# TensorE's order within a sub-step: probabilities times values ahead of the scores, in a fused attention and expert block

### Which function is being tuned?

```python
h = _layernorm(x) * (1 + ca) + sa
q, k, v = proj_chunk(Wq, bq), proj_chunk(Wk, bk), proj_chunk(Wv, bv)   # segments of 128
out = _attn(q, k, v)
kd, vd = k[..., dil_idx, :], v[..., dil_idx, :]                        # every fourth token
for off in (1, 2):
    for sign in (-1, 1):
        ...
        out = out + where(valid, _attn(q, kd[:, nc], vd[:, nc]) * 0.25, 0.0)
x = x + ga * (out @ Wo + bo)
h = _layernorm(x) * (1 + cb) + sb
# 8 experts of rank 64, the best 2 by softmaxed gate logits: silu(h Wu) * (h Wv), then Wo
x = x + gb * ffn(h)
```

### Which lines change?

In each sub-step TensorE issues the probabilities times values, and the transposition back, ahead of both scores. In sub-step 4 the transposed maxima come ahead of the projection to values. In sub-step 9 the transposed maxima stay behind the scores, and so become the sub-step's last work. ScalarE makes `own_copy` in the odd sub-step before, and evacuates the maxima of sub-step 9 behind the exponential. VectorE normalises in even sub-steps. The work itself is the same.

```diff
 # TensorE
+                    if t == 4 and on(p):
+                        maxima_transposed(p, 1)
                     if t == 4 and on(p + 3):
                         project_v(p + 3)
-                    if t == 4 and on(p):
-                        maxima_transposed(p, 1)
...
                         experts_up(p - 1, (t - 12) // 2, t % 2)
-                    if on(p):
-                        scores_for_exp(p, u, t)
-                    if on(p + 1):
-                        scores_for_max(p + 1, (u + 1) % RING, t)
-                    if t == 9 and on(p + 1):
-                        maxima_transposed(p + 1, 0)
                     if t >= 2 and on(p):
                         probs_times_v(p, u, t - 2)
...
                     if t >= 4 and t % 2 == 0 and on(p):
                         own_transposed(p, (t - 4) // 2)
+                    if on(p):
+                        scores_for_exp(p, u, t)
+                    if on(p + 1):
+                        scores_for_max(p + 1, (u + 1) % RING, t)
+                    if t == 9 and on(p + 1):
+                        maxima_transposed(p + 1, 0)
                     if t == 3 and on(p + 3):
                         project(p + 3, 0)
 # ScalarE
-                    if t == 0 and on(p - 1):
-                        own_copy(p - 1, 6)
-                    if t >= 4 and t % 2 == 0 and on(p):
-                        own_copy(p, (t - 4) // 2)
...
-                    if t == 9 and on(p + 1):
-                        max_evac(p + 1, 0)
+                    if t >= 3 and t % 2 and on(p):
+                        own_copy(p, (t - 3) // 2)
...
                     if on(p):
                         exps(p, t)
-
+                    if t == 9 and on(p + 1):
+                        max_evac(p + 1, 0)
 # VectorE
-                    if t == 1 and on(p - 1):
-                        normalise(p - 1, 6)
...
-                    if t >= 5 and t % 2 and on(p):
-                        normalise(p, (t - 5) // 2)
+                    if t >= 4 and t % 2 == 0 and on(p):
+                        normalise(p, (t - 4) // 2)
+                    if t == 0 and on(p - 1):
+                        normalise(p - 1, 6)
                     if on(p + 1):
                         maxima(p + 1, t)
```

### What does the profiler show before the change?

The page is one execution under the profiler, slowest core; times in us unless marked ns, Lnnn a source line. Parts: engine busy times, 40 slices in busy tenths (PEclk is TensorE's granted clock), DMA queues, the critical chain, the costliest instruction groups (busy, mean ns, idle before and its releaser), DMA issues.

```text
span 2541.2 us, 69357 instructions
## 1 busy us (share of the span) xinstructions
PE 2439.7 (96%) x25064; PEld 2177.7 (86%) x25064; DVE 2105.0 (83%) x5469; ACT 1657.8 (65%) x3575; POOL 1224.8 (48%) x1232
## 2 busy tenths in 40 slices
PE   3499999999999999999999999999999999999997
PEld 2388889889888988988988898898898889889886
DVE  3368888888888888888889888888888888888884
ACT  3356666667666667666766666666676666666652
POOL 3235455545545544554554554455455455445432
PEclk7679999999999999999999999999999999999998
DMA  4653564455455445445545545554654554464410
GB/s 109 84 90 66 91 98 74 84 100 79 81 97 87 79 90 98 76 83 101 79 81 96 91 77 88 99 76 81 101 85 77 95 92 78 86 100 77 72 40 24
DMA packets 226818, 213.69 MB, mean 84 GB/s; under 512 B 47392, under 2 KB 218024, under 8 KB 226480
## 3 DMA queue, kind: packets, MB, share of 16 engines
q1 hardware_dynamic: 226480, 209.26, 49.0%
HBM read 80.90 MB, written 22.37 MB: 41 GB/s over the span
## 4 chain that ended last, share of the span: by engine, by line
PE 93%; DVE 1%; DMA 1%; SPq 1%; POOL 1%; issue 1%; ACT 1%; POOLq 0%; DVEq 0%; ACTq 0%
PE ps_o L663 18%; PE ps_d L456 14%; PE ps_d L457 12%; PE ps_d L458 12%; PE ps_o L674 6%; PE ps_s L643 5%; PE ps_m L628 5%; PE ps_s L645 4%; PE ps_m L630 4%; PE ps_d L530 3%; PE ps_d L588 2%; PE ps_o L681 2%; PE ps_o L667 2%; PE ps_d L580 2%; PE ps_d L496 1%; PE ps_d L559 1%
## 5 line engine op out<-in xcount | busy, mean ns | idle before, releaser
L1003 DVE TENSOR_REDUCE mx<-ps_m 128x16 f32<-128x512 f32 x1024 | 698.8, 683 | 74.6 <-PE ps_m L630 68.9
L792 ACT ACTIVATE probs<-ps_s 128x512 f32<-128x512 f32 x1024 | 593.3, 593 | 154.9 <-PE ps_s L645 151.8
L663 PE MATMUL ps_o<-v_blk,probs 128*128 128x68 f32 x4096 | 659.4, 279 | 1.7 <-DVE o_grp L1021 0.9
L663 PEld LDWEIGHTS ps_o<-v_blk,probs 128*128 128x128 f32 x4096 | 553.9, 193 | 2.4 <-issue 1.1
L628 PE MATMUL ps_m<-KS,QS 96*128 96x128 bf16 x2048 | 345.3, 222 | 28.4 <-ACT KD L774 26.7
L643 PE MATMUL ps_s<-QS,KS 106*128 106x128 bf16 x2048 | 349.0, 224 | 7.3 <-DMA QS<-mT 7.3
L1232 POOL TENSOR_TENSOR s_act<-s_act,wexp 128x512 f32<-128x512 f32 x128 | 133.7, 1044 | 437.6 <-DVE wexp L1086 276.9
L630 PE MATMUL ps_m<-KD,QS 96*128 96x128 bf16 x2048 | 340.9, 220 | 0.0
L645 PE MATMUL ps_s<-QS,KD 106*128 106x128 bf16 x2048 | 340.7, 220 | 0.0
L643 PEld LDWEIGHTS ps_s<-QS,KS 106*128 106x128 bf16 x2048 | 190.4, 99 | 99.9 <-issue 81.4
L1021 DVE TENSOR_TENSOR o_grp<-ps_o,rsum 128x320 f32<-128x320 f32 x512 | 251.7, 492 | 17.6
(11 more groups left out here) (137 smaller groups left out, 6550.2 us busy)
## 6 DMA issues: line engine op xcount, KB each, us to landing
QS<-parts SPq DMA_DIRECT2D x384, 128.0 KB, 4.7
KS<-parts SPq DMA_DIRECT2D x384, 128.0 KB, 6.4
gates<-g_scr SPq DMA_DIRECT2D x64, 384.0 KB, 3.7
v_dil<-v_scr SPq DMA_DIRECT2D x256, 68.0 KB
x_in<-in_L_attn_x_dram SPq DMA_DIRECT2D x64, 256.0 KB, 4.1
x_res<-in_L_attn_x_dram SPq DMA_DIRECT2D x64, 256.0 KB, 2.6
out_dram<-x_res SPq DMA_DIRECT2D x64, 256.0 KB, 4.6
QS<-mT SPq DMA_DIRECT2D x256, 20.0 KB
```

Of the source, the lines that this page charges most:

```text
L663: mm = nc.tensor.matmul(bank[:, at:at + 4 * VW], pr[:, 1, :], v_blk[:, i, k * HP + j, :, :].rearrange("p g w -> p (g w)"), start=True, sto ...
L792: nc.scalar.activation(probs[:, t % PROBS, :, :, :].rearrange("p k n q -> p (k n q)"), ps_s[t % 2][:, :], ACT.Exp).then_inc(exp_done, 1)
L1003: nc.vector.tensor_reduce(mx[:, i, j, :, :].rearrange("p k s -> p (k s)"), ps_m[t % 2][:, :].rearrange("p (s n) -> p s n", n=ND), AX_X, AL ...
```

### How fast was the old version?

| | before |
|---|---|
| median of three runs | 2547.55 us |
| the profiled execution | 2543.03 us, span 2541.2 us |
| TensorE products busy | 2439.7 us (96%) |
| VectorE busy | 2105.0 us (83%) |
| ScalarE busy | 1657.8 us (65%) |
| GpSimd busy | 1224.8 us (48%) |
| chain that ended last | TensorE 93% |
| mean granted TensorE clock | 0.973 |

### What was predicted before the run?

The prediction took TensorE to bound the kernel, its products being 96% of the span. Two lost covers, together 2.0 us in each of 64 pairs, add 128 us to 2547.55: about 2676 us, 2635 to 2725 in 8 of 10 cases.

### What happened to the run time?

New time over old: 1.0588, so slower.

The changed kernel takes 2698.2 us (median of four runs, 2692.0 to 2699.5) where the kernel before took 2547.02 us beside it: 1.0588 times as long, 95% interval 1.0569 to 1.0606, so 151.2 us slower. The profiled execution took 2692.0 us; its mean granted TensorE clock is 0.976, before 0.973, so the loss is not the clock's.

A forecast was written before the change was run, and what follows sets the result against it.

The forecast's parts named there:

- The main cause: Sub-step 4's maxima and sub-step 10's norm transposition lose cover for ScalarE copies: 1.1 and 0.9 us a pair.
- No gain from the order as such: All sub-steps: TensorE's same products already follow one another without a gap, so reordering them alone gains nothing.
- Further waits, put at nothing: VectorE's normalisation moves into even sub-steps, 0 and 8 already full; some waits may follow, counted as nothing.
- strongest rival: Both copies stay covered, TensorE spares 0.04 us in each of 1024 sub-steps: 2507 us; faster by over 0.2%: 0.06.

### Why the prediction held, and where two of its terms did not

**The main cause was as predicted.** In an engine that works its list in order, a product that waits holds all that stand behind it. The change put two products directly behind work whose copy out of PSUM they need. The transposed maxima of sub-step 4 stood before behind the value projection, 1.44 us of products, during which ScalarE copied the query projection out of the shared bank; now they stand directly behind the query projection and wait for that copy. And the norm's transposition of sub-step 10 stood before 1.0 us behind the transposed maxima of sub-step 9, with the probabilities times values between; now it follows at once and waits for an exponential and an evacuation. The prediction put these at 1.1 and 0.9 us in each of 64 pairs. The trace after has 1.16 and 0.87 us; of the first, 0.14 us pass from the copy's end to the maxima, where the prediction had allowed 0.04. With the value projection alone put back ahead of the maxima the kernel took 2620.06 us instead of 2698.2, with sub-step 9 alone in its old order, on TensorE and on ScalarE, 2654.37 us, and with both 2581.68 us: 116.5 of the 151.2 us lost, 77%, hang on these two places.

The Trainium skill, page "TensorE: Matmul & The Clock Gate", section "Step-by-step: what each phase is for", says that matrix products stay in program order and that only weight loads are pulled ahead. The trace agrees: the first product of the value projection, which runs at that point without a wait when it is put first, started 0.09 us behind the stalled maxima and not in the 1.3 us before them.

**"No gain from the order as such" was wrong.** With the value projection again ahead of the maxima, the scores first again in sub-steps 9 and 15, and GpSimd's sum over the groups held back until VectorE is done with its low part beside it, the probabilities times values still stood first in 14 of 16 sub-steps. That kernel took 2528.28 us, 18.9 us less than before, and a pair 36.99 us instead of 37.32. Summed by sub-step, the 0.33 us lie in the odd ones. Half of it, 0.17 us, is the block of twelve products of probabilities and values in sub-steps 5, 7 and 13: behind a projection or an expert product it takes 0.845 us from its first start to the next block's, and behind scores it took 0.90. Another 0.05 us are the gate products of sub-step 11 (0.91 to 0.87 us). The wait added on GpSimd is not the source: in the kernel before the sum starts only behind that low part, in every pair between 1000 and 1500 us. The prediction took products as following without a gap in either kind of work, so that no order is cheaper; its strongest rival, 0.04 us spared in each sub-step, had the sign right, at twice the 0.02 us measured. Why the change-over is cheaper was not tried.

**"Further waits, put at nothing" was wrong, and by more.** Three waits came to 0.84 us a pair. Two, 0.60 us, are in sub-steps 1 and 2: the scores are now last in a sub-step, so the maxima of sub-step 15 come later, and VectorE works from them straight on to the low part of the expert activations (the full value less its rounded copy), for which TensorE's expert transposition waits, and then to the normalisation moved into its sub-step 0, for which the product behind that transposition waits. The prediction had named this normalisation and VectorE's full sub-step 0, and priced them at nothing; it had not seen that later scores make the whole sub-step late. With the two places above put back, the scores of sub-step 15 put first again too and the normalisation left where it was, the kernel took 2549.96 us instead of 2581.68, and 0.05 us of the 0.60 stayed. So it was mainly the scores. The third wait is in sub-step 12: GpSimd's sum over the groups comes earlier, because the normalisation ahead of it does, and runs beside VectorE's low part of the second norm, which takes 1.39 us in the median instead of 0.93; with the sum held back until the low part is done it takes 0.68 us, and the kernel 2528.28 us instead of 2549.96.

The two errors have opposite signs: 0.84 lost less 0.41 spared (the five waits add up to 2.87 us a pair, and the pair grew by 2.46) is 0.43 us a pair, 28 us of 64 pairs, and the predicted 2676 us lie 22 us below the measured 2698.2. The range of 2635 to 2725 us held because these two were small beside the two waits, not because they were seen.

The other theory, that VectorE's fuller sub-steps were the limit and the waits for ScalarE only its symptom, does not hold for the two main waits: put back, they took 116.5 us with them. It holds in part for the three smaller ones, in which TensorE does wait for VectorE: 0.84 us a pair are 54 us of 64 pairs, of which the 34.3 us left with the two places put back are what the order's own gain did not hide.

### What carries over to other kernels?

Before reordering an engine that is never idle, list for each product what it waits for and which block now runs between the release and the wait: the block's length from start to start is the cover, and where the reorder takes it away the cost is the releaser's latency less what is left. Look at the other end too: a block that comes later in its sub-step makes its readers later, and a reader that comes earlier can run beside something that it slows. Where an order has a small gain of its own (here 0.3 us of 37 us a pair), it shows only when the covers are kept.

### What did the runs show of the hardware?

VectorE and GpSimd slowed each other here where both worked in SBUF. VectorE's low part (two inputs in SBUF) took 1.45 us when GpSimd's sum had started 0.37 us before it and 0.68 us when the sum was held back. GpSimd's next operation, which started 0.47 us before that low part ended, took 1.06 us instead of 0.75. In the kernel before, the low part ran beside the end of another GpSimd operation and took 0.93 us in the median. The Trainium skill, page "SBUF — State Buffer", section "Who interferes with whom", says that a VectorE instruction with two SBUF inputs contends with a GpSimd instruction that reads SBUF; its section "Summary: rules for kernel authors" says that the second one to issue is blocked until the first finishes. The trace agrees roughly: the sum ended by its record at 1014.31, the low part at 1014.86, 0.55 us later, where it needs 0.68 alone.

The price of a change-over on TensorE depended on what stood ahead: the same twelve products took 0.845 us behind a projection or an expert product, in the changed kernel and the five run from it, and 0.90 us behind scores, in all seven. Behind the transposed maxima they took 0.90 us too.
